# A channel contraction kept channel-major between two layer norms

### Which function is being tuned?

```python
x = x + layer(_gn(x), ...)     # layer 0
x = x + layer(_gn(x), ...)     # layer 1

def layer(z, ...):
    zn = _layer_norm(z, ln_in_g, ln_in_b)
    a = sigmoid(zn @ W_ag + b_ag) * (zn @ W_ap + b_ap)
    b = sigmoid(zn @ W_bg + b_bg) * (zn @ W_bp + b_bp)
    g = sigmoid(zn @ W_g + b_g)
    tri = einsum('...ikc,...jkc->...ijc', a, b)
    return g * (_layer_norm(tri, ln_out_g, ln_out_b) @ W_z + b_z)
```

### What was edited?

`tri` is kept channel-major, as the products lie in PSUM, so its copies are contiguous; banks 2 and 5 are copied by VectorE. The squares of bank 0 go to SBUF and the others back into their own PSUM bank, each after its copy. VectorE adds the banks of squares and the first three plain ones, GpSimd the last four; two further adds fold four channels into one. TensorE reads the positions of one operand in a stride of four for the contraction, and reads `tri` in a stride of 32 elements when it turns it. The masks in the constants and the order of the reciprocals follow the new order of channels.

```diff
-        tri = y[:, :].rearrange("j (i c) -> j i c", c=C)
+        tri = y[:, :]
+        tri_blocks = tri.rearrange("j (r b) -> j r b", b=M)
 ...
             def add_banks(L, e):
-                pool.wait_ge(s_tri_copy, E_BANKS * L + e + 1)
-                if e >= 2:
-                    pool.wait_ge(s_acc, (POOL_E - 1) * L + e - 1)
-                so_far = tri[:, :, 0:CE] if e == 1 else acc[:, :, :]
-                nc.gpsimd.tensor_tensor(acc[:, :, :], so_far, tri[:, :, CE * e:CE * (e + 1)], ALU.add).then_inc(s_acc, 1)
+                if e in COPY_DVE:
+                    pool.wait_ge(s_tri_copy_dve, len(COPY_DVE) * L + COPY_DVE.index(e) + 1)
+                else:
+                    pool.wait_ge(s_tri_copy, act_copies(L, e + 1))
+                if e == PLAIN_DVE + 1:
+                    pool.wait_ge(s_acc_dve, PLAIN_DVE * (L + 1))
+                else:
+                    pool.wait_ge(s_acc_pool, PLAIN_POOL * L + e - PLAIN_DVE - 1)
+                nc.gpsimd.tensor_tensor(acc[:, 0, :], acc[:, 0, :], tri[:, step_cols(e)], ALU.add).then_inc(s_acc_pool, 1)
 ...
-                for e in range(1, POOL_E):
+                for e in range(PLAIN_DVE + 1, E_BANKS):
                     add_banks(L, e)
 ...
-                    mm = nc.tensor.matmul(ps[:, e, N * i:N * (i + 1)], ab[:, C + c, :], ab[:, c, :], start=True, stop=True)
+                    mm = nc.tensor.matmul(ps[:, e, N * i:N * (i + 1)], ab[:, C + c, :],
+                                          ab[:, c, :].rearrange("k (b m) -> k m b", m=PG), start=True, stop=True)
 ...
             def tri_to_channels(L, k):
                 if k == 0:
-                    pe.wait_ge(s_tri_copy, E_BANKS * (L + 1))
-                    pe.wait_ge(s_tri_sq, E_BANKS * (L + 1))
+                    pe.wait_ge(s_tri_copy, COPIES_ACT * (L + 1))
+                    pe.wait_ge(s_tri_copy_dve, len(COPY_DVE) * (L + 1))
+                    pe.wait_ge(s_acc_sq, ADDS * L + 1)
 ...
-                    mm = nc.tensor.transpose(ps[:, T_BANK + k % 2, N * i:N * (i + 1)],
-                                             tri[:, PG * m:PG * (m + 1), :].rearrange("j i c -> j (i c)"), ident)
+                    mm = nc.tensor.transpose(ps[:, T_BANK + k % 2, N * i:N * (i + 1)], tri_blocks[:, :, m], ident)
 ...
                 if k >= P_BUFS:
                     pe.wait_ge(s_upd, STEPS * L + k - P_BUFS + 1)
+                else:
+                    pe.wait_ge(s_acc_sq, ADDS * L + D_BANK + k)
 ...
-            def tri_bank(L, e):
+            def tri_copy(L, e):
                 act.wait_ge(s_tri, E_BANKS * L + e + 1)
-                nc.scalar.activation(tri[:, :, CE * e:CE * (e + 1)].rearrange("j i c -> j c i"),
-                                     ps[:, e, :].rearrange("j (c i) -> j c i", c=CE), ACT.Copy).then_inc(s_tri_copy, 1)
-                if e >= 2:
-                    act.wait_ge(s_part_sq, E_BANKS * L + e - 1)
-                nc.scalar.activation(tri_sq[:, e % 2, :], ps[:, e, :], ACT.Square).then_inc(s_tri_sq, 1)
+                nc.scalar.activation(tri[:, step_cols(e)], ps[:, e, :], ACT.Copy).then_inc(s_tri_copy, 1)
+
+            def tri_square(L, e):
+                if e in COPY_DVE:
+                    act.wait_ge(s_tri_copy_dve, len(COPY_DVE) * L + COPY_DVE.index(e) + 1)
+                else:
+                    act.wait_ge(s_tri_copy, act_copies(L, e + 1))
+                squares = acc[:, 1, :] if e == 0 else ps[:, e, :]
+                nc.scalar.activation(squares, ps[:, e, :], ACT.Square).then_inc(s_tri_sq, 1)
 ...
-            def bank_square_sums(L, e):
+            def tri_copy(L, e):
+                dve.wait_ge(s_tri, E_BANKS * L + e + 1)
+                nc.vector.tensor_copy(tri[:, step_cols(e)], ps[:, e, :]).then_inc(s_tri_copy_dve, 1)
+
+            def add_squares(L, e):
                 dve.wait_ge(s_tri_sq, E_BANKS * L + e + 1)
-                nc.vector.tensor_reduce(part_sq[:, e, :], tri_sq[:, e % 2, :].rearrange("j (c i) -> j i c", c=CE), AX.X,
-                                        ALU.add).then_inc(s_part_sq, 1)
 ...
+                nc.vector.tensor_tensor(acc[:, 1, :], acc[:, 1, :], ps[:, e, :], ALU.add).then_inc(s_acc_sq, 1)
+
+            def add_plain(L, e):
 ...
+                so_far = tri[:, 0:BANK] if e == 1 else acc[:, 0, :]
+                nc.vector.tensor_tensor(acc[:, 0, :], so_far, tri[:, step_cols(e)], ALU.add).then_inc(s_acc_dve, 1)
 
             def tri_sums(L):
 ...
+                for e in range(1, E_BANKS):
+                    if e + 1 in COPY_DVE:
+                        tri_copy(L, e + 1)
+                    add_squares(L, e)
+                    if e <= PLAIN_DVE:
+                        add_plain(L, e)
+
+                dve.wait_ge(s_acc_pool, PLAIN_POOL * (L + 1))
+                dve.wait_ge(s_acc_sq, ADDS * (L + 1))
+                nc.vector.tensor_tensor(acc_half[:, :, :], acc[:, :, 0:BANK // 2], acc[:, :, BANK // 2:BANK],
+                                        ALU.add).then_inc(s_acc_half, 1)
+                dve.wait_ge(s_acc_half, L + 1)
+                nc.vector.tensor_tensor(tot[:, 0:2, :], acc_half[:, :, 0:N], acc_half[:, :, N:2 * N], ALU.add).then_inc(s_tot, 1)
```

More of the change, by code:

```diff
@@ L63 @@
 CE = BANK // N
-POOL_E = 6
-PARTS = E_BANKS - POOL_E + 1
+COPY_DVE = (2, 5)
+COPIES_ACT = E_BANKS - len(COPY_DVE)
+ADDS = E_BANKS - 1
+PLAIN_DVE = 3
+PLAIN_POOL = ADDS - PLAIN_DVE
 P_BUFS, U_BUFS, GRS_BUFS, UPD_BUFS = 4, 3, 2, 3
@@ L99, in dve_results, with act_copies @@
     return STEPS * L + n - pool_results(L, n)
+def act_copies(L, n):
+    return COPIES_ACT * L + sum(e not in COPY_DVE for e in range(n))
 def last_group(k):
@@ L154, in of_sums @@
             return sums[:, at - outer * inner:at].rearrange("j (o n) -> j o n", o=outer)
[L156 to L159, removed]
+        acc = of_sums(2, BANK)
+        acc_half = of_sums(2, BANK // 2)
         tot = of_sums(6, N)
@@ L205, in build @@
         s_gb, s_xb = sem("s_gb"), sem("s_xb")
[L207 to L210, removed]
+        s_tri, s_tri_copy, s_tri_copy_dve, s_tri_sq = sem("s_tri"), sem("s_tri_copy"), sem("s_tri_copy_dve"), sem("s_tri_sq")
+        s_acc_sq, s_acc_dve, s_acc_pool = sem("s_acc_sq"), sem("s_acc_dve"), sem("s_acc_pool")
+        s_acc_half, s_tot, s_mean2, s_var = sem("s_acc_half"), sem("s_tot"), sem("s_mean2"), sem("s_var")
         s_var_raw = sem("s_var_raw")
@@ L550, in _ @@
                 for e in range(E_BANKS):
-                    tri_bank(L, e)
+                    if e not in COPY_DVE:
+                        tri_copy(L, e)
+                    tri_square(L, e)
                 tri_channels(L, 0)
@@ L623, in add_square_sums @@
-            def add_square_sums(L, e):
-                dve.wait_ge(s_part_sq, E_BANKS * L + e + 1)
                 if e >= 2:
[L627 to L637, removed]
@@ L639, in tri_sums @@
-            def tri_sums(L):
[L640 to L656, removed]
+                    dve.wait_ge(s_acc_sq, ADDS * L + e - 1)
@@ new lines, in add_squares @@
+                nc.vector.tensor_tensor(acc[:, 1, :], acc[:, 1, :], ps[:, e, :], ALU.add).then_inc(s_acc_sq, 1)
+            def add_plain(L, e):
+                if e in COPY_DVE:
+                    dve.wait_ge(s_tri_copy_dve, len(COPY_DVE) * L + COPY_DVE.index(e) + 1)
+                else:
+                    dve.wait_ge(s_tri_copy, act_copies(L, e + 1))
+                if e >= 2:
+                    dve.wait_ge(s_acc_dve, PLAIN_DVE * L + e - 1)
+                so_far = tri[:, 0:BANK] if e == 1 else acc[:, 0, :]
+                nc.vector.tensor_tensor(acc[:, 0, :], so_far, tri[:, step_cols(e)], ALU.add).then_inc(s_acc_dve, 1)
@@ new lines, in tri_sums @@
+            def tri_sums(L):
+                for e in range(1, E_BANKS):
[10 more added lines that the diff above has]
+                nc.vector.tensor_tensor(tot[:, 0:2, :], acc_half[:, :, 0:N], acc_half[:, :, N:2 * N], ALU.add).then_inc(s_tot, 1)
+                dve.wait_ge(s_tot, L + 1)
@@ L657, in tri_sums @@
                 nc.vector.tensor_tensor(tot[:, 2, :], tot[:, 0, :], tot[:, 0, :], ALU.mult).then_inc(s_mean2, 1)
-                dve.wait_ge(s_tot_sq, last * (L + 1))
                 dve.wait_ge(s_mean2, L + 1)
@@ L668, in tri_rstd @@
                 dve.wait_ge(s_tstd, L + 1)
-                first = P1 * RSTD_FIRST
-                for i in (slice(0, first), slice(first, N)):
-                    nc.vector.reciprocal(tot[:, 5, i], tot[:, 4, i]).then_inc(s_trstd, 1)
+                first = B * RSTD_FIRST
+                by_position = tot[:, 5, :].rearrange("j (b m) -> j m b", m=PG)
+                for b in (slice(0, first), slice(first, M)):
+                    nc.vector.reciprocal(by_position[:, :, b], tot[:, 4, :].rearrange("j (m b) -> j m b", m=PG)[:, :, b]
+                                         ).then_inc(s_trstd, 1)
             def gate_out(L, k):
@@ L725, in constants @@
     c[:, C_POOL:C_POOL + N] = same_channel / PG
```

(4 more changed lines are left out.)

### What does the profiler show before the change?

One profiled execution on the slowest core, in us unless ns is written; L12 is line 12 of the kernel. 1 busy time (PEld: TensorE's weight loads), 2 busy tenths in 40 slices (PEclk: granted clock), 3 DMA queues, 4 the chain that ended last, 5 costly groups with the idle time before them and its releaser, 6 DMA issues.

```text
span 154.3 us, 2282 instructions
## 1 busy us (share of the span) xinstructions
PE 109.3 (71%) x752; PEld 90.6 (59%) x752; DVE 123.5 (80%) x222; ACT 97.3 (63%) x184; POOL 114.3 (74%) x115
## 2 busy tenths in 40 slices
PE   0634993799996951999742599489999692499900
PEld 0524991357775941998722599235776691499800
DVE  0595499779995699868998539989999389988993
ACT  3010599959988997356441049998999899644300
POOL 4864998699999985079940663869999998509980
PEclk9999999559999995599996559879999999789995
DMA  5998008695000000000000000798400000000544
GB/s 133 337 356 339 0 0 185 155 139 74 0 2 4 0 0 0 0 0 4 0 0 0 0 0 0 163 155 189 43 0 2 4 0 0 0 4 4 200 184 156
DMA packets 20695, 10.93 MB, mean 71 GB/s; under 512 B 17323, under 2 KB 17579, under 8 KB 20684
## 3 DMA queue, kind: packets, MB, share of 16 engines
q1 hardware_dynamic: 20352, 10.49, 27.3%
q10 hardware_dynamic: 332, 0.30, 0.8%
HBM read 4.50 MB, written 2.10 MB: 43 GB/s over the span
## 4 chain that ended last, share of the span: by engine, by line
DVE 52%; PE 15%; ACT 14%; issue 6%; DMA 4%; POOL 4%; SPq 2%; DVEq 0%
DVE ab L616 18%; ACT y L510 6%; PE ps L392 6%; DVE zn L678 6%; DVE zn L606 5%; DVE ss L597 4%; DMA xt<-in_xc 4%; PE ps L406 4%; DVE xa L685 4%; POOL zn L324 4%; DVE zt L620 3%; DVE bn L572 3%; ACT zt L514 3%; DVE zt L629 2%; SPq L234 2%
## 5 line engine op out<-in xcount | busy, mean ns | idle before, releaser
L406 PE MATMUL ps<-w_pair,zt 128*128 128x320 f16 x256 | 40.5, 321 | 6.8 <-DMA zt<-hl 4.5
L406 PEld LDWEIGHTS ps<-w_pair,zt 128*128 128x128 f16 x256 | 25.8, 103 | 21.1 <-issue 10.1
L616 DVE TENSOR_TENSOR ab<-ps,sig 128x256 f32<-128x256 f32 x64 | 34.9, 609 | 3.3 <-ACT sig L505 3.2
L505 ACT ACTIVATE sig<-ps 128x384 f32<-128x384 f32 x64 | 30.8, 490 | 4.7 <-PE ps L406 2.1
L324 POOL TENSOR_TENSOR zn<-sig,zt 128x512 f32<-128x512 f32 x16 | 20.3, 1298 | 12.6 <-DVE zt L671 12.6
L291 POOL TENSOR_TENSOR hl<-zn,hl 128x496 f16<-128x496 f32 x16 | 17.9, 1132 | 7.7 <-ACT hl L499 7.7
L620 DVE TENSOR_REDUCE zt<-zt 128x128 f32<-128x512 f32 x16 | 16.8, 1051 | 6.2 <-ACT zt L514 6.2
L308 POOL TENSOR_TENSOR xa<-xa,gb 128x512 f32<-128x512 f32 x16 | 20.4, 1276 | 1.3
L392 PE MATMUL ps<-cst,y 128*128 128x128 f32 x128 | 18.8, 320 | 3.4 <-DVE y L592 3.4
L302 POOL TENSOR_TENSOR gb<-sig,b_out 128x512 f32<-128x512 f32 x16 | 20.4, 1274 | 0.2 <-ACT sig L505 0.2
L392 PEld LDWEIGHTS ps<-cst,y 128*128 128x128 f32 x128 | 18.5, 234 | 3.5 <-issue 1.8
(11 more groups left out here) (62 smaller groups left out, 153.3 us busy)
## 6 DMA issues: line engine op xcount, KB each, us to landing
xt<-in_xc SPq DMA_DIRECT2D x8, 256.0 KB, 5.6
xa<-in_x SPq DMA_DIRECT2D x8, 256.0 KB, 6.7
out<-xa SPq DMA_DIRECT2D x8, 256.0 KB, 2.0
zt<-hl SPq DMA_TRANSPOSE x16, 2.8
cst<-in_consts ACTq DMA_DIRECT2D x1, 131.0 KB, 4.8
raw<-in_weights ACTq DMA_DIRECT2D x1, 100.0 KB
cst<-in_consts ACTq DMA_DIRECT2D x1, 64.0 KB, 5.8
```

Of the source, the lines that this page charges most:

```text
L406: mm = nc.tensor.matmul(ps[:, pj_bank(g) + i, 0:2 * PROJ], zt[:, p // 2, :], w_pair[:, L, part].rearrange("r b w -> r (b w)"), start=(part ...
L505: nc.scalar.activation(sig[:, p[0]:p[-1] + 1, :].rearrange("q (n b) w -> q n b w", b=2), src[:, :, :, 0:GATES], ACT.Sigmoid).then_inc(s_si ...
L616: nc.vector.tensor_tensor(dst, src[:, :, :, GATES:PROJ], gate, ALU.mult).then_inc(s_ab, 1)
```

### How fast was the old version?

| | |
|---|---|
| time, median of 2 runs | 156.46 us (155.8 to 157.12) |
| time of the profiled execution | 156.12 us |
| its span | 154.3 us |
| busy PE / PEld | 109.3 / 90.6 us |
| busy DVE | 123.5 us |
| busy ACT | 97.3 us |
| busy POOL | 114.3 us |
| mean granted TensorE clock | 0.887 |
| layer 0: contraction starts / first gated output starts | 48.56 / 67.84 us |
| layer 1: contraction starts / first gated output starts | 120.83 / 140.39 us |

### What was expected?

The prediction took ScalarE (8.4 us of copies and squares) to bound the first part, then GpSimd as tail, with the squared mean 3 us earlier; two layers give 6 us of 156.46, hence 150.5 us, range 147.5 to 155.5.

### Faster or slower?

The kernel now needs 2.0% more time.

The changed kernel takes 158.96 us (median of 11 executions, 157.3 to 162.02); the kernel before, run beside it, 155.71 us (10 executions, 154.13 to 157.12). The ratio is 1.0199, with a 95% interval of 1.0145 to 1.0253: slower by about 3.1 us, and whether by more than 2% stays open. The ratio leaves out the executions that were more than 1.5% above the fastest of their kernel, so it differs a little from the ratio of the medians. The profiled execution of the changed kernel took 160.56 us, more than its median, with a span of 158.7 us; its stages are read against stages of before, not its total.

A forecast was written before the change was run, and what follows sets the result against it.

The forecast's parts named there:

- TensorE makes all banks in 7.41 us: Channel contraction in each layer: TensorE fills all eight banks in 7.41 us, the duration measured before the change.
- ScalarE's 8.4 us of work: Contraction to turning: six copies and eight squares on ScalarE at 0.6 us each, 8.4 us in all.
- The way to the other side: Contraction: strided reads cost 1.8 times, 13.3 us, each turned step gains 0.4 us, kernel 162 us; slower by over 2%: 0.12.
- ScalarE's copies and squares: Banks after the contraction: contiguous copies and squares estimated at 0.6 us each, against 1087 and 669 ns before.
- VectorE keeps pace; turning 3.5 us earlier: VectorE's whole-bank adds, 0.69 us each, keep pace; last copy ends near 57.6 instead of 61, so turning starts 3.5 us earlier.
- GpSimd as the tail, and the squared mean setting the first gate: After bank 4's copy, GpSimd's four adds end near 60.0; squared mean at 61.3 us, 3 us earlier than 64.35.
- Behind the first gate nothing changes: Steps behind the stage that ends at the first gated output stay paced as before.

### Why was the prediction wrong?

The prediction was 150.5 us (147.5 to 155.5) against 155.7 to 156.5 us before; the kernel measured 158.96 us. The main cause is one term: the contraction's streamed operand is read with a stride of four fp32 elements, and TensorE takes 14.77 us per layer for the contraction instead of 7.41. With that read alone made contiguous again the changed kernel took 151.48 us, and with that read alone made strided the kernel before took 162.43 us against 156.03.

- **"TensorE makes all banks in 7.41 us", carried over as it stood.** This step failed. That duration was measured with contiguous operands, and the change alters one of them. The forecast took ScalarE's 8.4 us of work as the limit of the stage, but at 14.77 us TensorE sets the pace: ScalarE waited 4.1 us for it ahead of its six copies in the first layer, and turning began 15.44 us after the contraction's start instead of 12.54.
- **The way to the other side.** The prediction did name a strided read as the strongest way to end slower, at 1.8 times the contraction (13.3 us) and 162 us, but gave only 0.12 to being slower by over 2%. The contraction grew 1.99 times. The other half of that scenario, 0.4 us more for each turned step, did not come: the turn's weight loads, now at a stride of 32 elements, went from a median of 142 to 189 ns, yet its matmuls stayed at a median of 273 ns, because the loads run beside them: four loads took 0.47 us before and 0.52 after, the four matmuls beside them 0.60 in both, in the later steps.
- **ScalarE's copies and squares.** Estimated at 0.6 us each, they measured 598 and 582 ns; the scattered copy had cost 1087. This held.
- **VectorE keeps pace; turning 3.5 us earlier.** This failed too. With the contiguous read put back, turning started only 1.90 us earlier. VectorE did not keep pace: its copy of bank 5 stood in its queue behind the adds and ended so late that ScalarE idled 1.86 us before the square of that bank. VectorE's adds were sized rightly (0.69 us forecast, 0.68 measured); the wait in its queue was left out.
- **GpSimd as the tail, and the squared mean setting the first gate.** This held only in part. The forecast had the squared mean 3 us earlier, and the gate with it. With the contiguous read put back, GpSimd could start its four adds only at 7.90 us after the contraction began (6.0 forecast), since it waits for VectorE's third plain add; they did end last among the sums (VectorE waited 1.53 us for them), but the squared mean came only 1.15 us earlier (14.64 us after the contraction began, against 15.79). The first gate came 1.80 us earlier, about as turning did (1.90): the gate needs the root of the variance, which ScalarE takes behind its copy of the third turned step. In the first layer of the kernel before, the variance was ready 0.63 us ahead of its root (65.31 and 65.94 us), in the changed kernel 1.20 us (66.67 and 67.87). With the contiguous read put back the two were level in the first layer (63.12 and 63.16) and 0.40 us apart in the second (133.38 and 133.78). Of these layers only the second of the kernel before had its sums clearly end last (138.44 and 138.47).
- **Behind the first gate nothing changes.** This held in the changed kernel: 52.93 us from the first gate of the first layer to the second contraction, against 52.99 before, and 13.91 us from the first gate of the second layer to the end, before and after.

So by the medians the change holds a gain of about 4.5 us (156.03 to 151.48), of which the traces show 3.5 in the stretches that were changed, and a loss of about 7.5 us (151.48 to 158.96). What is left open: in the profiled executions the stretch from the contraction to the first gate grew by 2.72 and 2.52 us, 5.24 together, more than the 3.1 us by which the kernel became slower. The times of the changed kernel go largely with the mean granted clock (157.3 us at 0.946, 162.02 at 0.883, the profiled one 160.56 at 0.892), and only the profiled one has a trace, so which stage holds the difference is not shown.

The Trainium skill, page Advanced Engine Details and Errata, section SBUF Cachelines, speaks of 16-byte lines in SBUF, of a penalty when each access goes to another line, and of at least two hits on a line that are needed to absorb the access latency. The runs agree: two 4-byte elements in 16 bytes gave 7.5 us, one gave 14.77. The traces show the rate, not the line itself.

### What carries over to other kernels?

A layout change moves the cost of reordering to whoever reads or writes with the stride; cost each operand's new access pattern on its own engine, and do not carry over a duration that was measured with a contiguous one. Here the streamed operand of an fp32 matmul could be read 8 bytes apart for almost nothing (7.5 us against 7.41) and 16 bytes apart only at half speed (14.77 us), while a strided weight load was hidden behind the matmuls. When work is shared between in-order queues, look for the copy that one engine needs and another keeps behind its adds: with the contiguous read put back, such a copy made ScalarE wait 1.86 us in the first layer and 1.87 in the second, and turning came 1.90 us earlier instead of 3.5. Follow a late step through the queues as well: here a late turn held back the gate through a root that stood behind its copy in ScalarE's queue.

### What did the runs show of the hardware?

The half rate of the strided stream does not follow TensorE's clock. In the changed kernel's first contraction the granted clock fell to 0.50 (1.2 GHz) and came back to 1.00 (2.4 GHz), with TensorE busy all the time. Windows of that stretch (length, then busy time and instructions touched for PE, PEld, DVE, ACT and POOL, granted clock, DMA share, GB/s):

```profile
50.00:51.00 1.00, 1.00 (x6) 1.00 (x5) 0.00 (x0) 0.97 (x2) 1.00 (x2) 0.50 0.00 0
51.00:52.00 1.00, 1.00 (x6) 1.00 (x6) 0.00 (x0) 0.41 (x2) 1.00 (x1) 0.50 0.00 0
...
53.00:54.00 1.00, 1.00 (x7) 0.91 (x6) 0.50 (x1) 0.00 (x0) 0.48 (x1) 1.00 0.00 0
```

Six or seven matmul instructions touch each of these microseconds, and over two microseconds (50 to 52 at 0.50, 53 to 55 at 1.00) it is eleven at either level. The two contractions of the kernel before with the strided read say it more sharply. A mean clock of 0.88 over 14.80 us means that some 3.6 us of them lay at the lower level (0.12 x 14.80 / 0.5), which would have added 1.8 us to work paced by the clock; the contraction was 14.79 us busy there and 14.75 us at a mean clock of 1.00.

The two uses of a stride also differ. These are the turn's weight loads and matmuls in the changed kernel, by source line (duration in ns as least, median and greatest; first and last start; shape):

```profile
L439 PEld LDWEIGHTS ps<-cst,y x64: 185/189/230, 63.2 to 148.6; 128*128 128x128 f32 x64
L439 PE MATMUL ps<-cst,y x64: 272/273/480, 63.2 to 148.7; 128*128 128x128 f32 x64
```

and the same in the kernel before, where the weights lay side by side:

```profile
L427 PEld LDWEIGHTS ps<-cst,y x64: 139/142/231, 61.1 to 143.8; 128*128 128x128 f32 x64
L427 PE MATMUL ps<-cst,y x64: 272/273/448, 61.1 to 143.9; 128*128 128x128 f32 x64
```

A stride of 128 bytes lengthens each weight load by 47 ns at the median and the matmul behind it by nothing. Squares written by ScalarE into the PSUM bank that they were read from took 582 ns, a little less than the 598 ns of a copy to SBUF.
